# Layer 1 of a graph network: summing edge rows and gathered rows by accumulating two transposes in PSUM

## The edit

The addition on VectorE is gone, with its semaphore `partial`. TensorE transposes the four tiles of `ea` into the bank, and then the four tiles of `xn` into the same bank without a new start, so that they are added. TensorE itself now waits for the edge rows (once for four groups) and for the gathered rows (every group). VectorE waits for the gathered rows of four groups at once, before it overwrites the staged indices.

```diff
-                        pe.wait_ge(partial, BODY * i + (j + 4))
+                        if g % 4 == 0:
+                            pe.wait_ge(edges_got[h], 16 * i + (16 * ((j + 3) // BODY) + 16 + 16 * h))
                         for t in range(TG):
                             nc.tensor.matmul(psS[:, g % 2, t * P:(t + 1) * P], ea[:, g, t, :], c["ident"][:], is_transpose=True, start=(t == 0), stop=False)
+                        pe.wait_ge(got[g], 64 * i + (64 * ((j + 3) // BODY) + 64))
+                        for t in range(TG):
+                            nc.tensor.matmul(psS[:, g % 2, t * P:(t + 1) * P], xn[:, g, t, :], c["ident"][:], is_transpose=True, start=False, stop=False)
...
-                    if dynamic and j % 4 == 0:
-                        held["rows"] = dve.snap(64 * i + (64 + 16 * j))
-                    rows_at = held["rows"] if dynamic else 64 * i + 64 + 16 * (j - j % 4)
+                    if dynamic and j % 4 == 3:
+                        held["rows"] = dve.snap(64 * i + (64 + 16 * (j - 3)))
+                    rows_at = held.get("rows") if dynamic else 64 * i + 64 + 16 * (j - j % 4)
...
-                    if inside(i, j, 4):
-                        if g4 % 4 == 0:
-                            dve.wait_ge(edges_got[g4 // 4], half_at)
-                        dve.wait_ge(got[g4], rows_at)
-                        nc.vector.tensor_tensor(ea[:, g4], ea[:, g4], xn[:, g4], ALU.add).then_inc(partial, 1)
                     if j % 4 == 3 and inside(i, j, 4) and inside(i, j, 9):
                         h = g4 // 4
+                        for g in range(g4 - 3, g4 + 1):
+                            dve.wait_ge(got[g], rows_at)
                         nc.vector.tensor_copy(stage[:, h], c["idx"][:, bass.ds(BODY * TG * i + TG * (j + 1) + 2 * HALF, HALF)]).then_inc(staged, 1)
```

More of the change, by code:

```diff
@@ L1265, in l1_edges @@
         psA = es.enter_context(nc.psum_tensor(fresh("psum"), [P, 2, 512], F32))
-        (loaded, numbered, cleared, blank, staged, gathering, loc_staged, keep_staged, turned_hot, hot, partial, s_ps, sT_ready, h_ps, h_ready,
-         theta_ps, biased, msg_ready, summed, halfway, added) = (sem() for _ in range(21))
+        (loaded, numbered, cleared, blank, staged, gathering, loc_staged, keep_staged, turned_hot, hot, s_ps, sT_ready, h_ps, h_ready,
+         theta_ps, biased, msg_ready, summed, halfway, added) = (sem() for _ in range(20))
         got = [sem() for _ in range(BODY)]
```

## The program it belongs to

```python
# x: normalised node rows, 6250 x 128; E = 206250 edges
x_c = x[center]
x_n = x[neigh]
s = edge_embeddings + x_c + x_n
h = silu(s) @ phi_w1 + phi_b1
theta_edge = silu(h) @ phi_w2 + phi_b2
edge_msg = x_n * theta_edge
agg = jax.ops.segment_sum(edge_msg, center, num_segments=N)
```

## Baseline

| | before |
|---|---|
| median of three runs | 15082.98 us (15079.98 to 15092.21) |
| profiled execution, its time | 15089.67 us |
| profiled execution, its span | 15087.9 us |
| TensorE matmul busy (PE) | 6382.9 us, 42% |
| TensorE weight load busy (PEld) | 5650.5 us, 37% |
| VectorE busy (DVE) | 6997.0 us, 46% |
| ScalarE busy (ACT) | 1928.5 us, 13% |
| GpSimd busy (POOL) | 6830.4 us, 45% |
| mean granted TensorE clock, share of full speed | 0.677 |

### One profiled run, no edit

The page is one execution under the profiler, slowest core; times in us unless marked ns, Lnnn a source line. Parts: engine busy times, 40 slices in busy tenths (PEclk is TensorE's granted clock), DMA queues, the critical chain, the costliest instruction groups (busy, mean ns, idle before and its releaser), DMA issues. The chain is left out here.

```text
span 15087.9 us, 155128 instructions
## 1 busy us (share of the span) xinstructions
PE 6382.9 (42%) x36088; PEld 5650.5 (37%) x36089; DVE 6997.0 (46%) x23355; ACT 1928.5 (13%) x4927; POOL 6830.4 (45%) x6978
## 2 busy tenths in 40 slices
PE   1013333333333337777776222222243445554544
PEld 0013333333333335555555222222233445444444
DVE  5962222222788865555555322222244444444444
ACT  0001111111222211111111000000010111111111
POOL 0016666666000026666665266666614444445444
PEclk9996666666666668888888566656655565566555
DMA  0214444443332324444446211111122111112115
GB/s 16 98 45 127 128 128 127 127 127 124 89 81 75 81 78 124 120 122 124 119 123 114 53 47 46 47 46 47 46 21 59 50 48 51 50 48 52 48 48 51
DMA packets 1188287, 1191.07 MB, mean 79 GB/s; under 512 B 263868, under 2 KB 984081, under 8 KB 1187892
## 3 DMA queue, kind: packets, MB, share of 16 engines
q0 software_dynamic: 250368, 580.54, 15.5%
q1 hardware_dynamic: 937520, 607.41, 14.3%
q10 hardware_dynamic: 132, 0.83, 0.0%
HBM read 843.48 MB, written 344.68 MB: 79 GB/s over the span
## 5 line engine op out<-in xcount | busy, mean ns | idle before, releaser
L913 POOL DMA_INDIRECT buf<-node_rows,buf x3504 | 3430.2, 979 | 2979.3 <-PE psum L1949 1349.8
L1332 POOL DMA_INDIRECT buf<-node_rows_ln,buf x1728 | 1725.9, 999 | 1079.7 <-DVE buf L1461 596.1
L608 POOL DMA_INDIRECT edge_rows_by_src<-buf x1728 | 1671.7, 967 | 1079.4 <-ACT buf L618 535.2
L927 PE MATMUL psum<-buf 128*128 128x129 f32 x3456 | 648.4, 373 | 1939.0 <-DMA buf<-node_rows,buf 1905.3
L655 PE MATMUL psum<-buf 128*128 x3456 | 711.4, 372 | 1713.9 <-ACT buf L627 1262.7
L927 PEld LDWEIGHTS psum<-buf 128*128 128x128 f32 x3456 | 628.5, 285 | 1958.9 <-DMA buf<-node_rows,buf 1030.4
L1949 PE MATMUL psum<-buf 128*128 128x132 f32 x3456 | 632.5, 365 | 1708.6 <-DVE buf L2019 1624.8
L655 PEld LDWEIGHTS psum<-buf 128*128 128x128 f32 x3456 | 642.6, 277 | 1770.5 <-issue 1769.7
L1949 PEld LDWEIGHTS psum<-buf 128*128 128x128 f32 x3456 | 614.6, 276 | 1757.3 <-issue 1757.3
L906 DVE TENSOR_SCALAR buf<-buf 128x128 f32<-128x128 f32 x3472 | 771.6, 299 | 742.3 <-issue 437.3
L937 DVE TENSOR_TENSOR buf<-buf,psum 128x129 f32 x864 | 250.7, 290 | 1553.5 <-remote 1411.2
(11 more groups left out here) (301 smaller groups left out, 12223.0 us busy)
## 6 DMA issues: line engine op xcount, KB each, us to landing
buf<-edge_rows_by_src SPq DMA_DIRECT2D x114, 1056.0 KB, 8.5
buf<-edge_rows_by_src SPq DMA_DIRECT2D x110, 1024.0 KB
buf<-in_edge_attr SPq DMA_DIRECT2D x864, 128.0 KB
buf<-loc_rows_by_dst SPq DMA_DIRECT2D x112, 512.0 KB
buf<-loc_rows_by_src SPq DMA_DIRECT2D x110, 512.0 KB
buf<-node_rows,buf POOLq DMA_INDIRECT x3504
running_sums<-buf SPq DMA_DIRECT2D x108, 512.0 KB
edge_rows_by_src<-buf SPq DMA_DIRECT2D x139, 260.0 KB, 2.6
```

What stands on the lines that cost most here:

```text
L608: nc.gpsimd.indirect_dma_start(rows, bass.IndirectOffsetOnAxis(ap=at[:, h, t:t + 1], axis=0), st[:, h, t, :], None).then_inc(scattered[h], 16)
L913: nc.gpsimd.indirect_dma_start(rows[:, t, 0:used], None, table, bass.IndirectOffsetOnAxis(ap=stage[:, t:t + 1], axis=0)).then_inc(sem, 16)
L927: last = nc.tensor.matmul(ps[:, q // 3, (q % 3) * W:(q % 3) * W + width], oh[:, 2 * q + s, :], rows[:, 2 * q + s, 0:width], start=(s == 0) ...
L1332: nc.gpsimd.indirect_dma_start(xn[:, j, t, :], None, table1, bass.IndirectOffsetOnAxis(ap=stage[:, j // 4, at:at + 1], axis=0)).then_inc(g ...
```

## Expected

The prediction took TensorE, at less than full speed, to set the pace of layer 1's edge loop: 1.04 us added less 0.5 us credited, about +0.5 us on 432 groups, +220 us, giving 15300 us (14880 to 15560).

## Measured

New time over old: 1.0042, so close to no change.

| | before | after |
|---|---|---|
| median | 15076.41 us (15021.88 to 15107.94, 23 runs) | 15132.69 us (15096.29 to 15167.71, 23 runs) |
| ratio | 1 | 1.0042, 95% interval 1.0033 to 1.005 |
| profiled execution: its time, its span | 15089.67, 15087.9 us | 15172.53, 15170.3 us |
| PE, DVE, POOL busy | 6382.9, 6997.0, 6830.4 us | 6553.6, 6734.8, 6773.2 us |
| mean granted TensorE clock | 0.677 | 0.685 |

The kernel became slower by 56 us. The profiled execution after was itself 40 us above its median and the one before 13 us above its own, so differences between the two profiles overstate it.

What follows compares the result with a forecast made beforehand.

Steps and rivals of the forecast that it cites:

- TensorE sets the pace, so added work costs its issue time multiplied by 6.49 / 3.74: Layer 1 edge loop: TensorE, below full speed, sets the pace, so four added transposes cost 1.04 us per group.
- The size of the transposes: Layer 1 edge loop: the four added float32 transposes take 0.60 us of TensorE issue per group.
- 0.5 us of the wait before the transposes comes back: Layer 1 edge loop: of TensorE's removed 0.57 us wait per group, only 0.5 us is credited, part being overlapped.
- its 758.3 us of waiting: Layer 1 edge loop: VectorE mostly waits, 758.3 us for TensorE's result; the change removes its 0.68 us addition per group.
- The rival: Layer 1 edge loop: transposes vanish in gaps, 0.57 us per group lost, 14840 us; chance of faster by over 0.2%: 0.33.

## Afterwards

### Why the prediction was right in direction and four times too large

The main cause of the measured loss is the work added to TensorE: four transposes per group of tiles, with nothing returned for the addition that VectorE no longer makes. This was shown with the kernels cut off behind the edge loop of layer 1: before took 8406.34 us, the change 8445.98 us, and the change without its new transposes 8398.27 us. So the transposes cost 48 us and the removal gave 8 us, within the spread of the runs. In the traces of these three, one each, the loop from the first gather to the last running sum took 2873.2 us before, 2885.6 us without addition and transposes, and 2921.4 us with the change: 36 us for the transposes and 12 us for the removal. The whole kernel went from 15076.41 to 15132.69 us, 56 us; 15300 us had been predicted, 224 us more than before.

Two runs of whole kernels fit this split less well. Four transposes added to the kernel before, with its addition kept, made it 23 us slower (interval 5 to 44 us), and the removal of the addition with nothing in its place made it 44 us slower (ratio 1.0036, 1.0023 to 1.0049). Where the second loss is made isn't shown; in the cut kernels, which end behind the loop, it isn't there.

**"TensorE sets the pace, so added work costs its issue time multiplied by 6.49 / 3.74" (the time of a group over the time in which TensorE can issue one): this step failed.** It priced the transposes at 1.04 us per group. Measured: 48 / 432 = 0.11 us in the cut kernels, and 23 / 432 = 0.05 us with the addition kept. Two added float32 products of the same issue time made the kernel 31 us slower by the medians (ratio 1.0013, 0.9997 to 1.0029), so it isn't a matter of transposes. Late results do not mean an engine without spare time: in the trace results came up to 9.8 us after their records ended, but the loop swallowed about three quarters or more of the work added.

What the traces show of the pace is an alternation. GpSimd makes the gathers of two or three groups at 0.97 to 1.0 us each and 0.30 us between them, and then pauses (164 times for over 1.5 us before, 3.6 us in the mean; 177 times and 3.8 us after), until a message frees its buffers. Before, the gathers had 1725.9 us of work and 1079.7 us of idle time in this loop. In the cut kernels the idle time went from 1128.9 us to 1180.9 us with the removal and to 1201.8 us with the transposes: only 21 of the 48 us that the transposes cost appear there, and 18 us more passed behind the last gather, a stretch that differed as much between two kernels without them, one cut and one whole (24.8 and 42.3 us). By which path the transposes delay the messages isn't shown. One thing gives part of their work back: in the cut kernels the granted clock of the loop was 0.86 of full speed with them and 0.83 without, and each record of the product by `w1` took 691 ns against 734. How much time that returned was not measured.

**The size of the transposes was also read too high.** The 0.60 us of one timeline row includes the end of the last transpose, which overlaps what follows. From group to group an undisturbed TensorE went from 3.74 to 4.17 us, 0.43 us more. Put into the same sum, this alone would have given 0.43 x 6.49 / 3.74 = 0.75 us per group and, less the 0.5 us, about 106 us in all, still twice the measured loss.

**"0.5 us of the wait before the transposes comes back": this step failed too.** The wait for VectorE did vanish (161.5 us in 340 groups before), yet the transposes of the edge rows still had 213.1 us of idle time before them in 394 groups, now put down to issue: 0.54 us per group after 0.57. The wait was not what held the loop. A result that is there earlier is worth nothing if the message comes no sooner. With the addition put back on VectorE but used by nobody, the kernel was no slower than the change (ratio 1.0031 to before, against 1.0042), so VectorE's time was worth nothing either, as predicted from its 758.3 us of waiting. The two mistakes work against each other: a cost of 449 us that was measured as 48, and a return of 216 us of which nothing showed. With the cost alone put right, the sum would have said 168 us faster, so the right direction is in part luck.

**What was not in the sum: the addition slowed the gathers.** A gather took 993 to 999 ns in the three kernels with the old addition and nothing else added, and 970 to 974 ns in all five without an addition; an unused one brought back 995 ns. The median stayed at 944 to 947 ns throughout: the mean moves with the long ones, of which 185 took over 1.1 us before and 107 after. The Trainium skill, GPSIMD Engine Reference, section Key points, says that GpSimd shares its SBUF interfaces with VectorE and contends with its instructions that have two SBUF inputs; the traces agree, with some 24 ns of 995 in the mean. In the cut kernels the removal alone took 34 us from the gathers and added 52 us to their idle time, so this gain did not shorten the loop either.

**The rest.** The cut kernels show 40 of the 56 us by their medians. In the profiles the loop from the first gather to the last sum is 54 us longer with the change on the first chip (2834.2 to 2887.8 us) and 48 us on the chip of the cut kernels, so nearly all of the 56 us may be made there. The same code ahead of the loop took 20 us more or less in the three cut kernels, which may be why whole times split less well. The unchanged layers behind it move too: in two profiles on one chip, of kernels that differ only in layer 1, the later gathers and their waits took 6545.9 and 6423.9 us, 122 us apart, in part scatter from one execution to the next. Whether the rest comes from the changed program, and why, is not known; nothing was tried on it.

**The rival**, the loss of 0.57 us per group with the transposes vanishing in gaps (14840 us), was half right: the transposes did mostly vanish and the clock rose (0.82 to 0.86), but there was nothing to gain.

### What to carry to other kernels

In a loop in which no engine is busy all the time, add up busy and idle time of the engine that feeds the buffers (here the gathers) and ask what ends its waits; shortening another engine's work pays only if that event comes sooner. Before moving work, price both halves apart: the removal alone here gave nothing, and the added work alone cost 0.05 to 0.11 us of the 0.43 us that it takes to issue. With effects of 0.3%, compare the stage by itself, from its first to its last instruction: here unchanged code ahead of it moved by 20 us, and the stages behind it by more than the effect.

### What the runs showed of the hardware

- TensorE's records can end long before its results are there: 9.8 us in the timeline of the kernel after, where two results (the sums and the product by `w2`) arrived within 0.13 us of each other. In its edge loop GpSimd paused 177 times for over 1.5 us, 24% of the loop's time. Three results per group are taken up by other engines (the sums, the product by `w2`, the running sums). Of the 428 that were taken up more than 3 us after their record's end, 328 were taken up within these pauses, and in eight of ten pauses the nearest of them came 1.3 to 2.6 us after the last gather. That is an order in time; whether the gathers hold TensorE back was not tried.
- The granted clock of the loop was 0.82 of full speed (2.4 GHz; the other level is 1.2 GHz) before and 0.86 after. It was 0.86 with four more transposes and 0.87 with two more products, and 0.83 with neither the addition nor the transposes. The Trainium skill, TensorE: Matmul & The Clock Gate, section "PE-mode transpose", says that the full clock does not engage for transposes. In this mixed loop that doesn't show: with them the granted clock rose as with products of equal issue time (0.86 and 0.87).
- Waits that are always met cost nothing that can be measured: ten waits per body of eight groups, added to TensorE, gave a ratio of 1.0005 (0.9994 to 1.0015).
